# Attention and a mixture of experts: norms without a mean, first loads by tile, logits by token

**Trace summary.** How to read it: one execution, slowest core, us unless ns; L and a number is a source line. 1 busy time by engine, 2 the same in 40 slices (tenths; PEclk the granted TensorE clock), 3 DMA queues, 4 the chain that set the end, 5 groups by cost and what they waited for, 6 DMA issues and landing times.

```text
span 258.7 us, 3802 instructions
## 1 busy us (share of the span) xinstructions
PE 247.7 (96%) x1160; PEld 201.3 (78%) x1160; DVE 172.8 (67%) x355; ACT 127.5 (49%) x252; POOL 128.4 (50%) x115
## 2 busy tenths in 40 slices
PE   6999989999999899999999999999999999999991
PEld 1688878886887687888888888888888888888881
DVE  3867877386699668486566657876566664655646
ACT  3565342725645454494636546553644536455432
POOL 1411331234574656337566574657566575665712
PEclk9999999999999999999999999999999999999998
DMA  7999900066000000000002620110000000000002
GB/s 217 336 428 431 428 36 3 10 171 155 0 4 0 0 0 0 3 0 0 0 0 76 196 67 3 43 41 0 0 0 0 0 0 0 0 0 0 0 3 81
DMA packets 7709, 17.64 MB, mean 68 GB/s; under 512 B 1488, under 2 KB 4688, under 8 KB 6928
## 3 DMA queue, kind: packets, MB, share of 16 engines
q1 hardware_dynamic: 7424, 17.22, 19.2%
q10 hardware_dynamic: 272, 0.26, 0.3%
HBM read 16.29 MB, written 1.18 MB: 68 GB/s over the span
## 4 chain that ended last, share of the span: by engine, by line
PE 76%; DVE 12%; issue 4%; ACT 3%; POOL 2%; DMA 1%; DVEq 0%; POOLq 0%; ACTq 0%
PE psum L415 43%; PE psum L404 29%; DVE glu L1116 2%; DVE stats L947 2%; PE psum L430 2%; DVE x_sb L981 2%; POOL rstd L339 2%; DVE glu L1120 1%; DMA x_sb<-in_x 1%; ACT split L802 1%; PE psum L610 1%; ACT glu L796 1%; ACT guH L765 1%; DVE split L1110 1%; DVE y_sb L1028 1%
## 5 line engine op out<-in xcount | busy, mean ns | idle before, releaser
L344 POOL TENSOR_TENSOR guL<-w_raw,guH 128x512 fp32r<-128x512 f32 x48 | 62.8, 1308 | 89.2 <-ACT guH L765 89.2
L415 PE MATMUL psum<-zH,guH 128*128 128x512 f32 x192 | 75.9, 395 | 0.5 <-POOL guL L344 0.5
L415 PE MATMUL psum<-zH,guL 128*128 128x512 f32 x192 | 74.8, 389 | 0.0
L802 ACT CAST split<-glu 128x512 fp32r<-128x512 f32 x48 | 29.8, 620 | 86.2 <-DVE glu L1120 76.7
L404 PE MATMUL psum<-split 128*128 128x512 f32 x270 | 68.7, 390 | 0.9 <-ACT split L802 0.8
L348 POOL TENSOR_TENSOR split<-w_raw,split 128x256 fp32r<-128x256 f32 x47 | 52.2, 1112 | 15.7 <-ACT split L770 15.7
L404 PEld LDWEIGHTS psum<-split 128*128 128x128 f32 x270 | 50.4, 188 | 12.3 <-issue 1.5
L415 PE MATMUL psum<-zL,guH 128*128 128x512 f32 x192 | 59.2, 389 | 0.0
L1110 DVE TENSOR_TENSOR split<-glu,split 128x512 fp32r<-128x512 f32 x48 | 33.2, 692 | 27.6 <-ACT split L802 27.5
L415 PEld LDWEIGHTS psum<-zH,guH 128*128 128x128 f32 x192 | 36.1, 188 | 9.0 <-issue 1.0
L415 PEld LDWEIGHTS psum<-zL,guH 128*128 128x128 f32 x192 | 36.0, 188 | 7.6
(11 more groups left out here) (106 smaller groups left out, 192.9 us busy)
## 6 DMA issues: line engine op xcount, KB each, us to landing
w_raw<-in_ffn_w SPq DMA_DIRECT2D x6, 1536.0 KB, 16.8
turned<-comb_rows SPq DMA_DIRECT2D x12, 128.0 KB, 3.1
kv<-comb_rows SPq DMA_DIRECT2D x12, 128.0 KB, 3.0
w_att<-in_w_qkvo SPq DMA_DIRECT2D x4, 256.0 KB, 4.7
out<-att SPq DMA_DIRECT2D x8, 128.0 KB, 1.8
x_sb<-in_x SPq DMA_DIRECT2D x3, 256.0 KB, 4.8
turned<-comb_rows SPq DMA_DIRECT2D x8, 64.0 KB, 2.2
kv<-comb_rows SPq DMA_DIRECT2D x8, 64.0 KB, 2.1
```

Source lines behind the costliest of these rows:

```text
L344: nc.gpsimd.tensor_tensor(guL[:, j, :], w_raw[:, c, 0:GU], guH[:, j, :], ALU.subtract).then_inc(guL_ready, 1)
L415: mm = nc.tensor.matmul(dst, a, right[second], start=start and n == 0, stop=stop and n == last)
L802: nc.scalar.copy(gluH[:, j, :], glu[:, j, :]).then_inc(gluH_ready, 1)
```

**Old kernel.**

| what | before |
|---|---|
| median of 3 runs | 260.78 us |
| profiled execution, its own time | 260.72 us |
| its span in the profile | 258.7 us |
| TensorE matmul busy | 247.7 us (96%) |
| VectorE busy | 172.8 us (67%) |
| GpSimd busy | 128.4 us (50%) |
| ScalarE busy | 127.5 us (49%) |
| mean granted TensorE clock | 0.996 of full speed |

**Reference program.**

```python
def norm(v):                       # no gain, no offset
    return (v - mean(v)) / sqrt(var(v) + 1e-5)

# x: 2 x 512 x 256
y = norm(x)
Q, K = relu(y @ Wq.T + bq) * decay, relu(y @ Wk.T + bk) * decay   # 16 heads of 16
V = y @ Wv.T + bv
out = Q @ (K.T @ V) / (Q @ K.sum(tokens) + 1e-6)                    # linear attention, per head
x = x + norm(out @ Wo.T + bo)
z = norm(x)
p = softmax(z @ gate_w.T)                                           # 32 experts
comb = the 8 largest of p, divided by their sum, else 0
y = sum over e of comb[:, e] * ((silu(z @ gate_proj[e]) * (z @ up_proj[e])) @ down_proj[e])
x = x + norm(y)                                                     # 96 inner columns per expert
```

**Modification.** The first two tiles of x come as one load each, on two queues, and K's weights and the constant matrices follow on ScalarE's queue. VectorE casts V's weights instead of ScalarE. The output weights and their bias are centred over the 256 output columns in place by ScalarE, so batch 0's attention output has no mean: its variance is a mean of squares by ScalarE, and the mean of x1 is the mean of x. The down weights are centred in place in SBUF by VectorE, a chunk per step, between their uses by batch 0 and by batch 1, so batch 1's last output has no mean either: tiles 1 and 3 have their squares taken on ScalarE, tiles 0 and 2 keep the statistics of VectorE, and the scaling reads PSUM. The router multiplies with tokens as the stationary side, so that logits come out by token and need no turn. The third K/V tile of batch 1 gets its bias on VectorE as the others do, not on ScalarE and GpSimd.

```diff
-            sp.dma_start(x_sb[:, 0, 0:2], x0_rows[:, 0:2]).then_inc(x_in[0][0], 16)
-            sp.dma_start(w_att[:, :, D_MODEL:2 * D_MODEL], w_qkvo[:, :, D_MODEL:2 * D_MODEL]).then_inc(wk_in, 16)
-            sp.dma_start(mats[:, :], c_mats).then_inc(mats_in, 16)
+            sp.dma_start(x_sb[:, 0, 0], x0_rows[:, 0]).then_inc(x_first[0], 16)
+            sp.dma_start(x_sb[:, 0, 2:4], x0_rows[:, 2:4]).then_inc(x_in[0][1], 16)
...
-            act.dma_start(x_sb[:, 0, 2:4], x0_rows[:, 2:4]).then_inc(x_in[0][1], 16)
+            act.dma_start(x_sb[:, 0, 1], x0_rows[:, 1]).then_inc(x_first[1], 16)
+            act.dma_start(w_att[:, :, D_MODEL:2 * D_MODEL], w_qkvo[:, :, D_MODEL:2 * D_MODEL]).then_inc(wk_in, 16)
+            act.dma_start(mats[:, :], c_mats).then_inc(mats_in, 16)
...
-            act.wait_ge(wv_in, 16)
-            nc.scalar.copy(wH[:, :, 2 * D_MODEL:QKV], w_att[:, :, 2 * D_MODEL:QKV]).then_inc(wvH_ready, 1)
...
             variance(LN_IN[1], BACK)
+            v_cols = slice(2 * D_MODEL, QKV)
+            dve.wait_ge(wv_in, 16)
+            nc.vector.tensor_copy(wH[:, :, v_cols], w_att[:, :, v_cols]).then_inc(wvH_ready, 1)
             ln_apply(LN_IN[1], y_sb[:, 0], rows(x_sb, 0), y_front, BACK, range(2, 3))
...
+            def center_output_weights():
+                act.wait_ge(wo_in, 16)
+                act.wait_ge(bias_in, 16)
+                rows_out = [w_att[:, k, QKV:] for k in range(KD)] + [bias_sb[:, 2 * D_MODEL:]]
+                for n, row in enumerate(rows_out):
+                    nc.scalar.activation(squares[:, n, :], row, ACT.Copy, scale=-1.0 / D_MODEL,
+                                         accum_out=wo_mean[:, n:n + 1]).then_inc(wo_summed, 1)
+                for n, row in enumerate(rows_out):
+                    act.wait_ge(wo_summed, n + 1)
+                    nc.scalar.activation(row, row, ACT.Identity, bias=wo_mean[:, n:n + 1]
+                                         ).then_inc(wo_centered if n < KD else bo_centered, 1)
+            def square_projection():
+                for t in range(TILES):
+                    act.wait_ge(att_biased, t + 1)
+                    nc.scalar.activation(squares[:, t, :], att[:, 0, t, :], ACT.Square, scale=1.0 / 16,
+                                         accum_out=mean_sq[:, 0, t:t + 1]).then_inc(att_squared, 1)
+            def square_x1():
+                act.wait_ge(shift_ready, LN_ATT[0] + 1)
+                for t in range(TILES):
+                    act.wait_ge(att_squared, t + 1)
+                    act.wait_ge(x1_ready, t + 1)
+                    nc.scalar.activation(squares[:, t, :], x1[:, 0, t, :], ACT.Square, scale=1.0 / 16,
+                                         bias=shift[:, LN_ATT[0], t:t + 1],
+                                         accum_out=mean_sq[:, 1, t:t + 1]).then_inc(x1_squared, 1)
...
             split_gu(0, 0, 0)
+            center_output_weights()
             out_turned(qT, 0, 0, oT_psum, oT_ready, WIDE[0])
             keys(1, range(1))
             split_gu(1, 1, 1)
-            center(LN_ATT[0], att[:, 0], rows(att, 0), att_back)
+            square_projection()
             keys(1, range(1, 2))
-            act.wait_ge(kv_psum, TILES + KV_POOL + 1)
-            nc.scalar.copy(kv[:, 1, KV_POOL, :, 0:P],
-                           kv_bank(1, KV_POOL).rearrange("p (m e) -> p m e", e=P)).then_inc(kv_raw, 1)
+            square_x1()
             keys(1, BACK)
...
             keys_values(1, range(1))
-            norm_projection(0, project=True)
-            center_projection(0)
+            input_means()
+            projection(0, range(TILES))
+            mean_squares(LN_ATT[0], 0, att_squared)
             keys_values(1, range(1, 2))
             residual(0, range(TILES))
-            stats_x1(0, range(TILES))
-            variance(LN_X1[0])
+            keys_values(1, range(2, 3))
+            mean_squares(LN_X1[0], 1, x1_squared)
             keys_values(1, range(3, TILES))
...
+            def mean_squares(n, which, squared):
+                dve.wait_ge(squared, TILES)
+                nc.vector.tensor_scalar(vareps[:, n, :], mean_sq[:, which, :], LN_EPS, None, ALU.add).then_inc(ln_var, 1)
...
             def route(b):
-                for k in range(KD):
-                    product(bank(BANK_LOGITS[b]), gw[:, k, :], zH[:, b, k, :], k == 0, False)
...
+                for t in range(TILES):
+                    for n, (z, k) in enumerate(itertools.product((zH, zL), range(KD))):
+                        mm = product(bank(BANK_LOGITS[b])[:, 2 * t * EXPERTS:2 * (t + 1) * EXPERTS],
+                                     z[:, b, k, t * P:(t + 1) * P], gw[:, k, :], n == 0, n == 2 * KD - 1)
                 mm.then_inc(logits_psum, 1)
-            def turn_logits(b):
...
             def choose(b):
-                dve.wait_ge(turned_psum, b + 1)
-                logits = bank(BANK_TURNED_LOGITS[b])[:, 0:TILES * EXPERTS].rearrange("p (t e) -> p t e", t=TILES)
+                dve.wait_ge(logits_psum, b + 1)
+                halves = bank(BANK_LOGITS[b])[:, 0:2 * TILES * EXPERTS].rearrange("p (t h e) -> p h t e", t=TILES, h=2)
+                v = own(nc.vector.tensor_copy(low_logits[:, b], halves[:, 1]))
+                dve.wait_ge(dve_local, v)
+                v = own(nc.vector.tensor_tensor(logits[:, b], halves[:, 0], low_logits[:, b], ALU.add))
...
+            def sum_rows(c):
+                nc.vector.tensor_reduce(dn_sum[:, c:c + 1] if isinstance(c, int) else dn_sum[:, bass.ds(c, 1)],
+                                        w_raw[:, c, GU:W_CHUNK], AX_X, ALU.add).then_inc(dn_summed, 1)
+            def center_rows(c):
+                dve.wait_ge(dn_summed, c + 1)
+                rows = w_raw[:, c, GU:W_CHUNK]
+                nc.vector.scalar_tensor_tensor(rows, dn_sum[:, bass.ds(c, 1)].to_broadcast([P, D_MODEL]), -1.0 / D_MODEL, rows,
+                                               ALU.mult, ALU.add).then_inc(dn_centered, 1)
-            def steps(b, first, last):
+            def steps(b, first, last, centered):
...
+                dve.wait_ge(dnL_ready, CHUNKS if b else GROUPS)
                 with dve.Fori(first - base, last - base - 1, 2) as g:
                     for j in range(2):
-                        step(b, g + j, j, g + (b * CHUNKS + base + j))
+                        c = g + (centered - (first - base) + j)
+                        step(b, g + j, j, g + (b * CHUNKS + base + j), lambda: sum_rows(c))
+                        center_rows(c)
...
-            steps(0, FIRST, CHUNKS)
+            steps(0, FIRST, CHUNKS, 0)
...
-            steps(1, 4, 8)
-            steps(1, 8, 16)
-            steps(1, 16, CHUNKS - 4)
+            steps(1, 4, 8, 8)
+            steps(1, 8, 16, 12)
+            steps(1, 16, CHUNKS - 4, 20)
...
-            center_last()
+            square_last()
...
+            def square_last():
+                for t in LAST_ON_ACT:
+                    act.wait_ge(moe_psum, banks_done(MOE_BANKS, 1, t))
+                    nc.scalar.activation(y_sb[:, 1, t, :], moe_rows(1)[t], ACT.Square, scale=1.0 / 16,
+                                         accum_out=moe_sq[:, t:t + 1]).then_inc(moe_squared, 1)
...
             def last_result(n, pair):
                 for t in pair:
-                    dve.wait_ge(moe_back, len(BACK) + t + 1)
-                    add_normed(n, t, moe[:, 1, t, :], moe[:, 1, t, :], x1[:, 1, t, :]).then_inc(result_ready, 1)
+                    add_normed(n, t, moe[:, 1, t, :], moe_rows(1)[t], x1[:, 1, t, :]).then_inc(result_ready, 1)
...
-            last_norm(LN_LAST[0], FRONT)
-            last_norm(LN_LAST[1], BACK)
+            v = last_stats(LN_LAST[0], FRONT[0])
+            last_variance(LN_LAST[0], FRONT[0], v)
+            v = last_stats(LN_LAST[1], BACK[0])
+            last_variance(LN_LAST[1], BACK[0], v)
```

More of the change, by code:

```diff
@@ L1 @@
+import itertools
 from contextlib import ExitStack
@@ L38 @@
 LN_LAST = (8, 9)
+LAST_ON_ACT = (1, 3)
 LN_EPS = 1e-5
 QKV = 3 * D_MODEL
-KV_POOL = 2
 FRONT, BACK = (0, 1), (2, 3)
@@ L88, in attention_moe_kernel @@
         shift = sb("shift", [P, NORMS, TILES])
+        squares = sb("squares", [P, TILES, D_MODEL])
+        mean_sq = sb("mean_sq", [P, 2, TILES])
+        dn_sum = sb("dn_sum", [P, CHUNKS])
+        moe_sq = sb("moe_sq", [P, TILES])
+        wo_mean = sb("wo_mean", [P, KD + 1])
         neg_half = sb("neg_half", [P, TILES])
@@ L91, in attention_moe_kernel @@
         zeros = sb("zeros", [P, 512], BF16)
-        gw = sb("gw", [P, KD, P], F32R)
-        stack = sb("stack", [2 * EXPERTS, EXPERTS])
+        gw = sb("gw", [P, KD, 2 * EXPERTS], F32R)
+        low_logits = sb("low_logits", [P, BATCHES, TILES, EXPERTS])
+        logits = sb("logits", [P, BATCHES, TILES, EXPERTS])
         top8 = sb("top8", [P, BATCHES, TILES, TOP_K])
@@ L146, in state_bank @@
             return a_bank(b, 1 + m if b == 0 else m)
-        def logits_T(b):
```

(128 more changed lines are left out.)

**Estimate beforehand.** TensorE was taken to bound the kernel nearly throughout (96% of the span), so only its pauses, head and tail count: 0.35 (head) + 0.8 (attention) + 0.75 (tail) = 1.9 us, loop nothing, so 258.9 us, range 257.5 to 260.2.

**Outcome.** The edit cost 0.93% of the run time.

The kernel takes 263.49 us (median of 20 runs, 261.87 to 266.0) where the one before takes 260.98 us (260.62 to 262.22) beside it: a ratio of 1.0093 (95% interval 1.0072 to 1.0114), slower by about 2.5 us, where 258.9 us were forecast. Two of the change's 20 runs, 265.85 and 266.0 us, count as slow; the ratio and its interval go by the other 18. The profiled execution spans 261.6 instead of 258.7 us. TensorE is busy for the same 96% of the span, but the chain that ended last (the work followed back from the last instruction, at each step to what it waited for) is another one.

The account below looks back on a forecast made before the run.

Parts of the forecast that it names:

- the loop: 24 steps: VectorE's added sum (about 0.4 us) and centring (0.45) fit its waits of 0.57 and 0.77 us; counted as nothing.
- the head: Start of kernel: half loads of x land sooner and the V cast leaves ScalarE's chain; K weights and cast limit it: 0.35 us.
- The attention: Squares on ScalarE replace VectorE statistics, so TensorE's whole 1.13 us pause should go; 0.8 us net.
- a cost set against it: Attention: six ScalarE passes over output weights, about 0.45 us each, overfill a 2.78 us gap, costing about 0.3 us.
- the tail: After the last matmul: GpSimd's root begins near 253.9 instead of 254.52 us and the scaling reads PSUM: 0.75 us.
- The slower way: Loop: waits already spent by silu, product, high half, low half; GpSimd sharing stretches new passes; 263.7 us; slower: chance 0.08.
- 16 short matmuls: Router, attention stretch: they replace four long ones and a turn at about the same TensorE time; shorter latency falls where TensorE is busy.

**Why the prediction was wrong.**

The change was forecast to save 1.9 us (258.9 us) and cost 2.5 us (263.49 against 260.98 us). Two steps failed: the loop, which was counted at nothing and lost about 4 us, and the head, which was counted as a gain and lost time. The attention gained more than was counted, as a cost set against it did not come; the tail gained about what was said.

**The loop, the main cause.** The forecast put VectorE's two new passes per step, a sum and a centring of the down weights, into waits that VectorE had (0.57 and 0.77 us), and counted nothing. The passes had the length assumed (0.41 and 0.42 us) and did fit. But the centring runs just as GpSimd begins its low half of the gate and up weights (the subtraction that leaves what the high part lacks), which then takes 1.51 us instead of 1.29, and this low half is on the ring that sets the pace: VectorE's product with the routing weights, which ends 0.55 us behind it, the up product, two casts on ScalarE, the next low half. A centred step in batch 1 went to 4.22 us where such steps had averaged (239.40 - 174.41) / 16 = 4.06 us. At the end of batch 0's loop two steps came out the other way round: the low half started 0.04 us first, at 149.66 us, and the centring took 1.53 us, so that these steps took 4.8 us (before: 4.1 and 4.6 us). With the same passes moved a little earlier in the step, into GpSimd's pause, the kernel took 260.17 us instead of 263.49, and the 28 steps from the 17th to the 45th silu, 23 of them centred, took 114.77 us instead of 119.05 (before: 114.73). With the sum and the centring left out these steps took 114.75 us, no less. That shows it: the loss is the time at which the centring runs, not the work that it adds. The wait that the forecast looked at was VectorE's. In the timeline before, such a wait, from 202.74 to 203.50 us, lay inside a GpSimd low half, from 202.72 to 204.01 us; the averages of waits do not tell it.

The Trainium skill, "SBUF — State Buffer", section "SBUF: two separate sides", says that VectorE and GpSimd have one pair of SBUF ports in common, that an operation of VectorE with two inputs in SBUF contends for it with a GpSimd operation that reads SBUF, and that the one that starts first keeps it for its whole instruction. The trace agrees on who pays: 0.42 us became 1.53 us for the centring that came second, and the low half that came second grew. It grew by less than the whole wait, by 0.22 us where the centring still had 0.35 us to run.

**The slower way was named, at a low chance.** As its strongest way to a slower time the forecast gave steps that hold TensorE 0.2 us each, with 263.7 us. That is nearly the result, with part of its mechanism (sharing with GpSimd) and of its reason (the waits were already spent by a chain of engines); but it had the new passes stretched, where in 22 of 24 steps GpSimd's low half was; and all slower ways together had a chance of 0.08. That the number came so near is in part luck: it had no loss in the head, and that loss was made up by an attention gain larger than counted.

**The head.** The forecast took 0.35 us off, from earlier x and from the cast of V's weights leaving ScalarE. x did come earlier (statistics at 3.10 instead of 3.99 us) and gave nothing, because the constant matrices, now third on ScalarE's queue instead of third on SyncE's, landed 5.4 us after their issue instead of 4.1. TensorE stood 1.54 us for them, and the K/V matmuls began at 9.21 instead of 8.11 us. Behind this pause the granted clock from 8 to 10 us was 0.50 of 2.4 GHz, the 1.2 GHz level, where it had been 1.00 (from 8 to 22 us the mean was 0.90): the first four K/V matmuls took 1.86 instead of 1.16 us, and by 18.85 us the lag was 1.79 us. With the loads put back alone the kernel took 262.32 us, those matmuls started at 8.21 us and the clock stayed at 1.00; so the loads explain the head's loss, and moving the cast gains nothing: ScalarE then stood 0.53 us for TensorE's turning of the normalised tile. The Trainium skill, "DMA: Bandwidth & Descriptors", section "Queues, rings and completion order", says that a DMA engine takes packets from the queues with work for it by turns. By that rule V's weights and the bias on the other queue would share the engines with the matrices. The later landing agrees with that, but no run here separates it.

**The attention: the mechanism was right, the size too small.** TensorE's pause of 1.13 us, in which it waited for the bias of batch 1's last K/V tile, went. The 0.3 us set against it, for six passes over the output weights that were to overfill a wait of ScalarE of 2.78 us, did not come: they took 2.5 us (22.75 to 25.27 us) and ended 0.36 us before ScalarE was needed. Even by the forecast's own six times 0.45 us, 2.7 us, they fitted. The router's 16 short matmuls took 1.79 us where its long ones and the turn had taken 2.02 us. With the centring moved and the first loads as before, the stretch gained 1.8 us in all (first silu at 48.99 instead of 50.80 us), where 0.8 us were counted; these parts are read from timelines, and no run takes them apart. In the change itself this is just what the late head took: its first silu begins at 50.83 us.

**The tail came about as said:** 0.75 us forecast, 5.87 - 5.2 = 0.67 us measured from the start of the last matmul to the end.

With both faults repaired (centring moved, loads as before) the kernel takes 258.20 us: the gains of attention and tail are there, and loop and head had hidden them. That this is near the 258.9 us forecast is partly luck: the head still gives next to nothing of its 0.35 us (K/V matmuls from 8.08 instead of 8.11 us), and the attention gives 1.0 us more than was counted.

**What to carry to other kernels.**

In this kernel a wait of VectorE was free for the centring only while GpSimd stood: the same 0.83 us of added work cost 4.3 us over 28 steps in one place of the step and nothing in another. The operations that met a GpSimd subtraction and paid or made it pay, the centring and the product, read two inputs from SBUF; the up product, which reads one of its two from PSUM, kept its 0.69 us beside another GpSimd subtraction (203.50 to 204.19 us beside 202.80 to 203.99). So look at the timeline of one step, with both engines side by side, before filling a wait that the averages show. When first loads are spread over queues, ask which load is waited for last, not which is waited for first: here 0.9 us won on x were paid for by the constants behind it with a first K/V matmul 1.1 us later and a lower clock. That a ring of other engines sets the pace is seen by adding up its pieces, 4.22 us here, even where TensorE's records fill the stretch (24.0 of 24.0 us from 120 to 144 us).

**What was not expected of the hardware.**

VectorE's product, which takes 0.69 us where GpSimd stands, ended 0.55 us after GpSimd's low half, whenever it started: it took 1.06 us in the kernel before and 1.29 us after, with the same distance. And 0.04 to 0.07 us decided who paid: the centring that started 0.06 us first took 0.41 us and the low half 1.51, the one that started 0.04 us second took 1.53 us and the low half 1.30. In all three cases the one that came second lost about 0.13 to 0.15 us less than a full wait: the product ended 0.55 us after the low half where it takes 0.69 alone, the centring 0.27 us after it where it takes 0.42, and the low half grew by 0.22 us for the 0.35 us that the centring still ran.
